# One transpose per token tile for q and k of two head pairs, into neighbouring buffers, and an earlier order of those tiles

### What is the reference?

```python
x = hidden_states                                   # (8, 2048, 1024) float32
x = x + 0.5 * ffn(layernorm(x), W_r, W_k, W_v, mu_r, mu_k)
x = x + attn(layernorm(x), ...)
x = x + 0.5 * ffn(layernorm(x), W_r, W_k, W_v, mu_r, mu_k)

def ffn(x, W_r, W_k, W_v, mu_r, mu_k):              # token shift, then two branches
    x_prev = concat([0, x[:, :-1]], axis=1)
    xr, xk = mu_r * x + (1 - mu_r) * x_prev, mu_k * x + (1 - mu_k) * x_prev
    return sigmoid(xr @ W_r.T) * (square(relu(xk @ W_k.T)) @ W_v.T)

def attn(hidden, ...):                              # 16 heads of 64, ranks 48 (q, k, v), 768, 512
    x = layernorm(hidden, ln1)
    Q = einsum('bsd,dhr,hre->bhse', x, q_U, q_V) + q_b
    K = einsum('bhsr,hrd->bhsd', einsum('bsd,dhr->bhsr', x, k_U), k_V) + k_b
    V = einsum('bhsr,hrd->bhsd', einsum('bsd,dhr->bhsr', x, v_U), v_V) + v_b
    attn = softmax(where(causal, Q @ K.T / 8, -1e9))
    h = hidden + (attn @ V) @ out_U @ out_V + out_b
    x2 = layernorm(h, ln2)
    return h + gelu(x2 @ fc1_U @ fc1_V + fc1_b) @ fc2_U @ fc2_V + fc2_b
```

### Which lines change?

- A token tile of q and k is moved by one DMA transpose of its 512 columns of `ST` where there were two of 256. `QS` is one tensor of three sets side by side, and `SET` puts the two pairs of a group into neighbouring ones; the order of the pairs in `kU` and of the bias follows it. The counts of the landing semaphores are halved.
- In the first group QK units run one block of four tiles ahead: tiles 4 to 7 stand in the prelude, behind V 0 to 3, and blocks 1 and 2 of the steps hold the V units of their own block and the QK units of the next; steps 6 to 11 hold only V 12 to 15. The scale of these steps is 1.25 instead of 2.35. The affine of the last x1T block moves from step 3 to step 1. The transposes of tiles 4 to 7 are issued behind those of the last x1T block.
- In the later groups QK units are due 5 steps ahead of their block instead of 3.
- The presets of `ST`, `qbB` and `qbr` go from VectorE to GpSimd.
- `CN0`, the first `f1V` and the first `f2U` change places, so that `f1V` 3 is loaded in phase 1 and `f1V` 0 at the start of phase 2, and the first transposes of phase 3 wait for a later count.

```diff
@@ -24,6 +24,8 @@
 EPS = 1e-5
 GC = 8 * (RQ + 1)
 
+SET = [1, 0, 1, 2] * 2
+
 WTENSORS = ["wrT", "wkT", "wvT", "kU", "qUT", "vU", "qVT", "kVTb", "vVT",
             "outU", "outV", "fc1U", "fc1V", "fc2U", "fc2V",
             "smalls", "bconsts", "outb_row", "fc2b_row"]
@@ -67,7 +69,7 @@
     kUp = np.zeros((128, NP // 2, CH, 2, 2, 2, RQ + 1), np.float32)
     for h in range(NH):
         s, p = h % 2, h // 2
-        kUp[:, p // 2, :, p % 2, 1, s, :RQ] = kU[:, h, :].reshape(CH, 128, RQ).transpose(1, 0, 2)
+        kUp[:, p // 2, :, SET[p] - min(SET[p // 2 * 2:p // 2 * 2 + 2]), 1, s, :RQ] = kU[:, h, :].reshape(CH, 128, RQ).transpose(1, 0, 2)
     g["kU"] = kUp.reshape(128, -1)
     qU = _f32(inputs["L0_attn_q_U"])
     qUT = np.zeros((128, NP, D), np.float32)
@@ -237,10 +239,15 @@
     x1T = [at("x1T%d" % b, CH * TB, BF16, (64, 0, 8, 16)[b]) for b in range(NB)]
 
 
-    QS = [at("QS%d" % i, 2 * T, BF16, (24, 32, 176)[i]) for i in range(3)]
-
-    CN = [at("CN%d" % b, 6 * TB, BF16, (40, 48, 56, 160)[b]) for b in range(NB)]
-    cs = [at("cs%d" % b, TB, BF16, (46, 54, 62, 166)[b]) for b in range(NB)]
+
+    QS = at("QS", 6 * T, BF16, 24)
+
+    def side(p):
+
+        return SET[p] - min(SET[p // 2 * 2:p // 2 * 2 + 2])
+
+    CN = [at("CN%d" % b, 6 * TB, BF16, (176, 48, 56, 160)[b]) for b in range(NB)]
+    cs = [at("cs%d" % b, TB, BF16, (182, 54, 62, 166)[b]) for b in range(NB)]
     vU = at("vU", 2 * CH * 384, BF16, 72)
 
     ST = at("ST", 4 * 512, BF16, 84)
@@ -265,8 +272,8 @@
     x2T = [at("x2T%d" % i, CH * TB, BF16, (120, 152)[i]) for i in range(2)]
     P1 = [at("P1%d" % b, 4 * TB, BF16, 104 + 4 * b) for b in range(NB)]
     f1U = at("f1U", CH * 512, BF16, 144)
-    f1V = [at("f1V%d" % q, 4 * 1024, BF16, (176, 184, 16, 24)[q]) for q in range(4)]
-    f2U = [at("f2U%d" % q, CH * 512, BF16, (40, 48, 56, 160)[q]) for q in range(4)]
+    f1V = [at("f1V%d" % q, 4 * 1024, BF16, (40, 184, 16, 24)[q]) for q in range(4)]
+    f2U = [at("f2U%d" % q, CH * 512, BF16, (176, 48, 56, 160)[q]) for q in range(4)]
     f2V = at("f2V", 4 * D, BF16, 0)
     HM = [at("HM%d" % i, 1024, BF16, 8 + 2 * i) for i in range(4)]
     P2 = at("P2", 4 * TB, BF16, 168)
@@ -626,6 +633,8 @@
         for t in range(4):
             sp_qk(sp, 0, t)
         sp_tr(sp, "B", NB - 1)
+        for t in range(4, 8):
+            sp_qk(sp, 0, t)
 
     def pe_phase0(pe):
         pe.wait_ge(t_id, 1)
@@ -746,18 +755,8 @@
                 dve_stats_b(dve, b - 1, 3)
         dve_rs_b(dve, b - 1)
 
-        dve.memset(ST[:, :], 0.0).then_inc(q_z, 1)
-        dve.memset(qbB[:, :], 0.0).then_inc(q_z, 1)
-        dve.memset(qbB[:, :].rearrange("p (i k s e) -> p i k s e", i=2, k=2, s=2)[:, :, 1, :, RQ:RQ + 1],
-                   1.0)._wait_ge(q_z, 2).then_inc(q_z, 1)
-
         for i, u in enumerate(early):
             dve_unit(dve, u)
-            if i == 1:
-
-                dve.wait_ge(d_bconst, 16)
-                dve.tensor_copy(qbr[:, :].rearrange("p (q e) -> p q e", e=128),
-                                bsl("qb", 0, NP).unsqueeze(2).to_broadcast([128, NP, 128])).then_inc(q_z, 1)
             if i in (1, 3):
                 dve_aff1(dve, i // 2)
         dve_aff1(dve, b - 1)
@@ -787,11 +786,13 @@
 
 
     early = [("G", 0), ("G", 1), ("Wq", 0, 0), ("Wq", 0, 1), ("Wq", 1, 0), ("Wq", 1, 1), ("qb", 0)]
-    prelude = [("QK", 0, t) for t in range(4)] + [("V", 0, t) for t in range(4)]
+    prelude = [(kind, 0, t + k) for kind, k in (("QK", 0), ("V", 0), ("QK", 4)) for t in range(4)]
     slots = [[] for _ in range(STEPS * NP)]
 
     def block_units(j):
-        return [(kind, 0, t) for kind in ("QK", "V") for t in range(4 * j, 4 * j + 4)]
+
+        return [("V", 0, t) for t in range(4 * j, 4 * j + 4)] + [
+            ("QK", 0, t) for t in range(4 * j + 4, min(4 * j + 8, NT))]
 
     def matmuls(u):
 
@@ -837,12 +838,12 @@
         g = STEPS * (2 * G - 1)
         jobs = [(g - 4, g + 1, ("Wq", p, h)) for p in (2 * G, 2 * G + 1) for h in range(2)]
         jobs += [(g - 4, g + 1, ("qb", G))]
-        jobs += [(g, step_of(2 * G, t // 4, 0) - 3, ("QK", G, t)) for t in range(NT)]
+        jobs += [(g, step_of(2 * G, t // 4, 0) - 5, ("QK", G, t)) for t in range(NT)]
         return jobs
 
     fill([(0, 1, u) for u in block_units(1)], 0, 1, lambda g: 9.0)
     fill([(2, 5, u) for u in block_units(2)], 2, 5, lambda g: 3.7)
-    fill([(6, 11, u) for u in block_units(3)], 6, 11, lambda g: 2.35)
+    fill([(6, 11, u) for u in block_units(3)], 6, 11, lambda g: 1.25)
     jobs = [j for G in range(1, NP // 2) for j in group_jobs(G)]
     jobs += [(12, step_of(4, t // 4, 0) - 2, ("V", 1, t)) for t in range(NT)]
     merge = [("A", jc, h) for jc in range(6) for h in range(2)] + [("ob",)]
@@ -893,10 +894,11 @@
                               kVTb[:, 128 * p:128 * (p + 1)], start=True, stop=True)
         elif kind == "qb":
             if u[1] == 0:
-                pe.wait_ge(q_z, 4)
+                pe.wait_ge(q_z, 3)
             for i in range(2):
                 p = 2 * u[1] + i
-                m = pe.matmul(bank[:, 128 * i:128 * (i + 1)], qbr[:, 128 * p:128 * (p + 1)],
+                o = 128 * side(p)
+                m = pe.matmul(bank[:, o:o + 128], qbr[:, 128 * p:128 * (p + 1)],
                               kVTb[:, 128 * p:128 * (p + 1)], start=True, stop=True)
         elif kind == "Wq":
             p = u[1]
@@ -982,7 +984,7 @@
             m = dve.tensor_copy(Gs[:, TB * u[1]:TB * (u[1] + 1)], bank[:, :])
         elif kind == "qb":
             if u[1] == 0:
-                dve.wait_ge(q_z, 3)
+                dve.wait_ge(q_z, 2)
             m = dve.tensor_copy(
                 qbB[:, :].rearrange("p (i k s e) -> p i k s e", i=2, k=2, s=2)[:, :, 0, :, :],
                 bank[:, 0:256].rearrange("p (i s e) -> p i s e", i=2, s=2)[:, :, :, 0:RQ + 1])
@@ -992,7 +994,7 @@
 
                 dve.wait_ge(d_ku, 16 * (p // 2 + 1))
             dst = WQK[:, GC * 4 * h:GC * 4 * (h + 1)].rearrange("p (c e) -> p c e", e=GC)
-            o = 4 * (RQ + 1) * (p % 2)
+            o = 4 * (RQ + 1) * side(p)
             m = dve.tensor_copy(
                 dst[:, :, o:o + 2 * (RQ + 1)].rearrange("p c (s e) -> p c s e", s=2),
                 bank[:, :].rearrange("p (c s e) -> p c s e", c=4, s=2)[:, :, :, 0:RQ + 1])
@@ -1002,9 +1004,9 @@
             if t == 0:
                 dve.wait_ge(u_ev, done("qb", G))
             if n >= 4:
-                dve.wait_ge(d_qt[t % 4], 32 * (n // 4))
+                dve.wait_ge(d_qt[t % 4], 16 * (n // 4))
             else:
-                dve.wait_ge(q_z, 3)
+                dve.wait_ge(q_z, 4)
             dst = ST[:, 512 * (t % 4):512 * (t % 4 + 1)].rearrange("p (h e) -> p h e", e=64)
             m = dve.tensor_tensor(dst[:, :, 0:RQ + 1],
                                   bank[:, 0:GC].rearrange("p (h e) -> p h e", e=RQ + 1),
@@ -1057,15 +1059,15 @@
         q, off = tile_no(p, j, i), 128 * diag(j, i)
         if i == 0 and p % 2 == 0:
             for k in range(4):
-                pe.wait_ge(d_qt[k], 32 * (2 * p + j + 1))
+                pe.wait_ge(d_qt[k], 16 * (2 * p + j + 1))
         if q >= 2:
             pe.wait_ge(a_exp, q - 1)
         else:
             pe.wait_ge(F0.sig if q == 0 else F0.kv, 15)
         for s in range(2):
             m = pe.matmul(SD[q % 2][:, TB * s + off:TB * (s + 1)],
-                          QS[p % 3][64 * s:64 * s + 64, T + 128 * i:T + 128 * (i + 1)],
-                          QS[p % 3][64 * s:64 * s + 64, TB * j + off:TB * (j + 1)],
+                          QS[64 * s:64 * s + 64, T * (2 * SET[p] + 1) + 128 * i:T * (2 * SET[p] + 1) + 128 * (i + 1)],
+                          QS[64 * s:64 * s + 64, 2 * T * SET[p] + TB * j + off:2 * T * SET[p] + TB * (j + 1)],
                           start=True, stop=True)
         m.then_inc(a_qk, 1)
 
@@ -1155,17 +1157,13 @@
             for b in (1, 2):
                 sp.wait_ge(d_sp[b], 16)
                 sp.wait_ge(F0.z, 4 * group("B", b) + 4)
-        if t == 0 and G == 1:
-
-            sp.wait_ge(F0.add, 16)
         if t == 0 and G:
 
             sp.wait_ge(a_qk, 40 * (2 * G - 1))
         sp.wait_ge(u_ev, done("QK", G, t))
-        for i in range(2):
-            sp.dma_start_transpose(c3(QS[(2 * G + i) % 3], T)[:, :, 128 * t:128 * (t + 1)],
-                                   ST[:, 512 * (t % 4) + 256 * i:512 * (t % 4) + 256 * (i + 1)]).then_inc(
-                                       d_qt[t % 4], 16)
+        lo = 2 * min(SET[2 * G], SET[2 * G + 1])
+        sp.dma_start_transpose(c3(QS, T)[:, lo:lo + 4, 128 * t:128 * (t + 1)],
+                               ST[:, 512 * (t % 4):512 * (t % 4 + 1)]).then_inc(d_qt[t % 4], 16)
 
     def sp_phase1(sp):
         for p, j, n in steps():
@@ -1223,7 +1221,7 @@
             for u, i0, i1 in slots[g]:
                 if i1 == matmuls(u):
                     dve_unit(dve, u)
-            if g == 3:
+            if g == 1:
 
                 dve_aff1(dve, NB - 1)
```

(24 more changed lines are left out.)

### What does the profiler show before the change?

How to read it: one execution, slowest core, us unless ns; L and a number is a source line. 1 busy time by engine, 2 the same in 40 slices (tenths; PEclk the granted TensorE clock), 3 DMA queues, 4 the chain that set the end, 5 groups by cost and what they waited for, 6 DMA issues and landing times.

```text
span 1125.8 us, 17161 instructions; the slowest of 8 cores (1115.3 to 1125.8 us)
## 1 busy us (share of the span) xinstructions
PE 1007.9 (90%) x6217; PEld 466.7 (41%) x6278; DVE 540.7 (48%) x1020; ACT 536.0 (48%) x646; POOL 185.8 (17%) x181
## 2 busy tenths in 40 slices
PE   3999998788698898669979899999999999999998
PEld 1444443444343344234433344444444444444443
DVE  6488988534253353345445996003021124745523
ACT  2426344424586677548778545333333363341321
POOL 2040340300000000200002222792000000032030
PEclk9999998989798999879999999999999999999999
DMA  9965199534212403863337779993030013331211
GB/s 181 202 182 138 18 182 183 117 67 69 57 33 46 75 20 55 122 107 62 62 58 193 210 106 150 192 178 75 1 75 1 1 33 67 52 113 56 56 75 75
DMA packets 130975, 105.41 MB, mean 94 GB/s; under 512 B 104656, under 2 KB 111952, under 8 KB 129616
## 3 DMA queue, kind: packets, MB, share of 16 engines
q0 software_dynamic: 19536, 53.85, 26.4%
q1 hardware_dynamic: 111360, 50.47, 20.1%
HBM read 94.16 MB, written 16.78 MB: 99 GB/s over the span
## 4 chain that ended last, share of the span: by engine, by line
PE 49%; SPq 21%; DVE 15%; issue 7%; DMA 5%; ACT 3%; POOL 0%; DVEq 0%; ACTq 0%
SPq L1166 13%; PE db L1471 9%; PE db L1437 9%; PE db L358 6%; SPq L1148 6%; PE db L384 5%; PE db L372 5%; DMA QS<-ST 3%; DVE st L423 3%; PE db L1450 2%; PE sd L1066 2%; PE db L1424 2%; PE ub L931 2%; SPq L602 2%; PE ct L1101 2%
## 5 line engine op out<-in xcount | busy, mean ns | idle before, releaser
L1076 ACT ACTIVATE AT<-sd 128x1024 bf16<-128x1024 f32 (+1 forms) x320 | 266.2, 898 | 142.4 <-PE sd L1066 139.9
L1066 PE MATMUL sd<-QS 64*128 64x512 bf16 (+3 forms) x640 | 105.4, 368 | 62.7 <-DMA QS<-ST 44.7
L1520 ACT ACTIVATE HM<-db,csts 128x512 bf16<-128x512 f32 x128 | 81.0, 685 | 138.7 <-PE db L1437 138.7
L1471 PE MATMUL db<-HM,f2U 128*128 128x512 bf16 x500 | 119.2, 379 | 2.0 <-ACT HM L1520 1.3
L1437 PE MATMUL db<-P,f1V 128*128 128x512 bf16 x504 | 119.6, 379 | 1.5 <-ACT P L1508 1.0
L921 PE MATMUL ub<-WQK,x1T 128*64 128x392 bf16 x1024 | 107.1, 347 | 2.1 <-DVE tta L412 1.6
L1101 PE MATMUL ct<-AT,VA 128*64 128x512 bf16 (+3 forms) x640 | 89.0, 358 | 9.7 <-DVE AT L1083 9.7
L1066 PEld LDWEIGHTS sd<-QS 64*128 64x128 bf16 x640 | 29.9, 94 | 137.6 <-issue 132.9
L1009 DVE TENSOR_TENSOR ST<-ub,qbB 128x392 bf16<-128x392 f32 x64 | 36.1, 566 | 94.0 <-PE ub L921 47.8
L1471 PEld LDWEIGHTS db<-HM,f2U 128*128 128x128 bf16 x512 | 50.0, 98 | 62.1 <-issue 2.9
L1437 PEld LDWEIGHTS db<-P,f1V 128*128 128x128 bf16 x512 | 50.0, 98 | 61.7 <-issue 1.7
(11 more groups left out here) (162 smaller groups left out, 1277.4 us busy)
## 6 DMA issues: line engine op xcount, KB each, us to landing
S<-xs POOLq DMA_DIRECT2D x32, 512.0 KB, 11.0
xs<-X SPq DMA_DIRECT2D x4, 2048.0 KB, 8.3
x_out<-S SPq DMA_DIRECT2D x15, 512.0 KB, 2.7
wr<-wrT POOLq DMA_DIRECT2D x4, 1024.0 KB, 17.0
X<-x_in SPq DMA_DIRECT2D x2, 2048.0 KB, 12.7
f1V<-fc1V POOLq DMA_DIRECT2D x16, 256.0 KB, 4.7
f2U<-fc2U POOLq DMA_DIRECT2D x32, 128.0 KB, 5.8
WQK<-kU POOLq DMA_DIRECT2D x4, 784.0 KB, 11.5
```

What stands on the lines that cost most here:

```text
L1066: m = pe.matmul(SD[q % 2][:, TB * s + off:TB * (s + 1)], QS[p % 3][64 * s:64 * s + 64, T + 128 * i:T + 128 * (i + 1)], QS[p % 3][64 * s:64 ...
L1076: act.activation(c3(AT[q % 4])[:, :, off:TB], c3(SD[q % 2])[:, :, off:TB], AF.Exp, scale=0.125)._wait_ge(a_qk, q + 1).then_inc(a_exp, 1)
L1471: m = pe.matmul(DB[2 + p2 // 2][:, TB * (p2 % 2):TB * (p2 % 2 + 1)], f2U[ic // 8][:, 512 * (ic % 8) + 128 * p2:512 * (ic % 8) + 128 * (p2 ...
L1520: m = act.activation(HM[i % 4][:, TB * e:TB * (e + 1)], DB[job_db[("H", b, i)]][:, TB * e:TB * (e + 1)], AF.Gelu_apprx_tanh, bias=scol("fc ...
```

### How fast was the old version?

| | before |
|---|---|
| median of 3 runs | 1128.24 us (1126.31 to 1143.64) |
| profiled execution, its own time | 1127.43 us |
| span of the profiled core (3 of 0 to 7) | 1125.8 us |
| spans of the cores | 1115.3 to 1125.8 us |
| mean granted TensorE clock of the cores | 0.965 to 0.974 of full speed |
| TensorE busy | 1007.9 us, 90% of the span |
| VectorE, ScalarE, GpSimd busy | 540.7, 536.0, 185.8 us |
| scores (L1066), TensorE busy and idle before | 105.4 us and 62.7 us |
| exp (L1076), ScalarE busy | 266.2 us |

### Faster or slower?

Run time went down by 4.4%.

| | before | after |
|---|---|---|
| median | 1128.82 us | 1079.21 us |
| ratio after / before, 95% interval | | 0.9559 (0.9523 to 0.9594) |
| spans of the cores, profiled execution | 1115.3 to 1125.8 us | 1064.2 to 1078.6 us |
| mean granted TensorE clock of the cores | 0.965 to 0.974 | 0.983 to 0.992 |
| first to last score on the profiled core | 228.1 to 629.1 us | 228.5 to 579.5 us |

The kernel is 49.6 us faster. The medians are over all runs; one of the four on each side (1143.64 us before, 1108.06 us after) was in a slower state, and the ratio leaves both out. The scores begin at the same time and end 50 us sooner (401.0 us against 351.0), so the whole gain arises in the attention.

What follows compares the result with a forecast made beforehand. The prediction took TensorE, busy 90% of the span, to set the end; gains of 7 + 10.5 + 10 + 4 + 1.8 = 33 us, less 3 us, gave 30 us, so 1098 us, range 1082 to 1119 us.

Steps and rivals of the forecast that it cites:

- the matrix work stays the same: Attention: only TensorE's 43.4 us of waits in 7 places for q and k transposes can be given back.
- the gap of 7.55 us: Start of the scores: four wider transposes and four QK units moved into the prelude turn about 7 us into work.
- 10.55 us wait: At 289 us, last block of the first pair: tiles made some six steps sooner remove all, counted as 10.5 us.
- 14 us wait of the fifth pair: Scores behind the 13.72 us transfer at 469 us: 10 us counted as gain.
- the small ones: Four smaller waits of the scores for transposes, 11.6 us together: 4 us counted as gain.
- two more steps of lead: Transfer at 469 us: with half the issues, this lead brings it ahead of the weight loads; 10 us counted.
- strongest objection: Attention: order after step 12 hardly changes, big transfer meets weights, wider transposes take twice as long; 1133 us, no separate chance.
- the sum: Whole kernel: 7 + 10.5 + 10 + 4 + 1.8 = 33 us of gain, less 3 us, gives 30 us.
- steps held by exp on ScalarE: Attention: without the waits, exp will hold some steps; 3 us taken off the gain.
- the presets that leave VectorE: VectorE's chain: a preset of 1.76 us leaves it, counted as a 1.8 us gain.

### Why the prediction fell short

**Verdict.** The forecast was 1098 us with 1082 to 1119 us; measured were 1079.21 us, 2.8 us below the range. The direction and the place, TensorE's waits for transposes in the attention, were right; the gain of 49.6 us was forecast as 30. What failed is the premise that these waits are all that the change can give back while "the matrix work stays the same": the products took 11 us less, at a higher clock, and a wait for VectorE of 8 us went as well.

**The main cause of the gain is the time of the sync queue.** In the attention that one in-order queue issues the transposes of q and k, 1.2 us for each whether it has 256 or 512 columns, and the copies that pack the context, 3.0 us for four. Before, it ran full ahead of the longest wait: 95% of the stretch from 405 to 471 us. A transpose then left 7.2 us at the median after its data was written, against 2.4 us after the change. One transpose where there were two takes 64 x 1.2 = 77 us out of the queue. With two transposes put back alone the kernel took 1122.0 us; with one tiny transpose more per tile, which nothing reads, 1123.1 us; with two tiny plain copies more per tile, the same queue time and no transpose more, 1124.2 us; the kernel before took 1128.7 to 1129.6 us beside them. So it is the queue's time that counts, not the bytes and not that they are transposes.

**The cost has a threshold.** One tiny copy more per tile (0.54 us) left the kernel at 1084.7 us, two brought 1124.2 us. A tile of staging is free again only when its transpose has landed, and there are four of them; the scores need theirs by a set step. With one copy a transpose left 4.7 us after its data was written, and VectorE waited 5.9 us in all for staging tiles; with two it left after 9.0 us, and VectorE waited 44.6 us. Where between the two the cost sets in was not measured.

**What the waits gave.** The forecast took 31.5 us of the 43.4 us in which the scores waited for transposes; 34.3 us went (43.4 - 9.1). The total was near by luck: one part was 6.6 us too large, and two were 8.9 us too small. At the start, the four QK units that the change puts in the prelude do fill the gap of 7.55 us; the scores start no sooner, but 5.5 us of work is gone from behind them. Of the 10.55 us wait before the last block of the first pair 6.62 us stay, where the forecast took all, on the ground that its tiles are made some six steps sooner. The last of them is made three steps sooner, in step 5 instead of 8, and it also brought forward the load of the next weights (issued at 255.71 us, the last three transposes from 255.22 us on), and the two still collide. The 14 us wait of the fifth pair went whole, where 10 were counted, and of the small ones nearly 9 of 11.3 us went, where 4 of 11.6 were counted (the forecast had subtracted the transfer's 13.7 us, not the wait's 14.0).

**The step about two more steps of lead was wrong.** The forecast let two steps more of lead, beside half the issues, bring the longest transfer ahead of the next weights. From step 12 on the list of units is the same with a due step of 3 or of 5 ahead, because QK units came first either way; the forecast had named this itself as its strongest objection. The wait there went only through the queue: the last transpose leaves 6 us ahead of the weights instead of together with them. The earlier order in the first pair, undone alone, gives 1082.7 us, a 3 us difference that the intervals do not tell from nothing.

**The step that failed is the sum, which counted the waits for transposes alone and left the matrix work as it was.** With the attention taken from first to last score, TensorE's idle time fell from 69.2 to 36.1 us (33.1 us) and its busy time from 332.9 to 316.0 us (16.9 us), together the 50 us (core 3 before, core 6 after, a slowest core of each). The forecast had no term for the busy time:

```profile
228.10:630.20 402.10, 332.94 (x3066) 156.75 (x3066) 183.40 (x404) 266.24 (x321) 28.34 (x54) 0.93 0.40 76
```

```profile
228.50:580.60 352.10, 316.02 (x3004) 149.26 (x3002) 182.95 (x401) 266.11 (x321) 28.77 (x54) 0.98 0.48 85
```

(Columns: length, busy time and count of TensorE, its weight loads, VectorE, ScalarE, GpSimd, then granted clock, DMA share, GB/s; before, then after.) Of the 16.9 us, 5.5 are the four units moved ahead of the stretch. The other 11.4 us are the same matrix products at a higher granted clock, 0.98 of full speed instead of 0.93. In the trace before, the granted clock was 0.50, the lower of the engine's two levels (1.2 GHz), from 289.2 to 294.0 us, behind the 10.55 us wait, and from 482.9 to 492.0 us, behind the 14 us wait, and 1.00 (2.4 GHz) in the 6 us behind the first of these and the 8 us behind the second; four score products took 1.04 us at the lower level and mostly 0.61 us at the upper. Two kernels compare equal work: with two transposes put back alone the products took 10.0 us more than with the change (326.0 against 316.0 us, at 0.94), and with the old order in the first pair put back they took 9.4 us less than before (323.6 against 332.9 us for 3066 matrix products in both).

The other missing term is VectorE. It waited 40.3 us for staging tiles to come free, and the causal masks stand behind these writes in its order of work: TensorE waited 9.3 us for masked tiles before, 1.4 us after. The longest of these waits shows the chain: VectorE stood 4.7 us until a staging tile was free, wrote it at 355.1 us and masked at 355.6 us, and TensorE, after 3.1 us of waiting, went on at 356.0 us. With two transposes put back alone TensorE waited 13.3 us for masked tiles again. These 7.9 us and the 11.4 us of faster products are nearly all of the 19.6 us by which the gain was larger than forecast; what the other terms missed nearly cancels.

**Two small terms were off.** For steps held by exp on ScalarE 3 us were taken off; TensorE's wait for exp went only from 16.3 to 17.4 us. And the presets that leave VectorE were counted as a gain of 1.8 us, which has the wrong sign. TensorE does get its first operand 2.7 us sooner (a wait of 1.9 us instead of 4.6), but then waits 4.6 us on the profiled core, 3.0 to 7.0 us over the eight cores, for the bias operand that GpSimd copies late, because it does so behind its own wait for the transposes of the third x1T block. With the presets back on VectorE alone the kernel took 1073.7 us, about 5 us less than with the change; the intervals overlap slightly, so the size is uncertain. The trace ties 2.2 us of it to the presets: the scores start that much sooner.

**The strongest objection** was that wider transposes take twice as long and that the big one still meets the weights. They take the same 1.2 us of the queue, and land after 2.6 us at the median instead of 2.4. The big one no longer meets the weights in the fifth pair, where it leaves 6 us ahead of them; in the first pair the last ones still do.

**Still open.** How far the higher clock is a result of each wait taken away was not tried by itself; nor was merging alone without the preset move, nor moving the pack copies to another queue. The new buffer layout was in every kernel but the one before; with two transposes put back it and the rest of the change gave 0.6% (1122.0 against 1128.7 us).

### What carries over to other kernels?

Where one in-order queue issues all transfers of a stage, add up its issue times over the stretch in which they fall due, plain copies included. A queue row without gaps is a full engine, even when the DMA engines are not (0.46 of their time in the full stretch here). Then fewer and wider transfers helped here, and more lead did not. Removing stalls on a busy TensorE was worth more than the stalls: here 33 us of idle time came with 11 us of faster products. Look also at what the freed chain triggers (here the next weights, which came forward with the last tile), and before moving work to an idle engine, at which wait it will stand behind.

A second queue is not a free way out for transposes. The Trainium skill, DMA: Bandwidth & Descriptors, section "Silent corruption: two transposing streams in flight at once", says that transposes issued from two engines can silently corrupt each other when they are in flight together, so that the later stream has to wait until the earlier one has completed; no run here shows it.

### What did the runs show of the hardware?

In these traces the issue of a DMA transpose costs the sync queue nearly the same whatever its width: 1.19 us at the median for 128 columns, 1.22 for 256, 1.21 for 512 and 1.29 for the 1024 of the x1T tiles (1.26 in the trace before), and the time to landing grows only from 2.3 to 3.4 us at the median (4.1 for the x1T tiles before). A plain copy within the on-core memory takes 0.54 us of the queue with 128 columns and 0.58 us with 64, so cutting a copy in two doubled its cost there. A transpose issued within a few microseconds of the next group's weights could land late: the two at 467.5 and 468.9 us before took 12.3 and 13.7 us (784 KB and 512 KB of weights were issued from 467.5 us on), and after the change the last two of the first group took 16.0 and 16.1 us.

The last of them was issued at 257.83 us, while GpSimd issued 2.3 MB of weights and biases (255.7 to 258.4 us):

```profile
257.83 16.11 DMA QS<-ST
```
